# Experts chosen in three groups of token tiles, first expert weights loaded a stage earlier, first K and V projected in the second attention's prologue

### What does this kernel compute?

```python
def _L1_xattn_ref(x, context, Wq, Wk, Wv, Wo, bo):      # 8 heads of 64
    q, k, v = heads(x @ Wq), heads(context @ Wk), heads(context @ Wv)
    attn = softmax(einsum('bhnd,bhmd->bhnm', q, k) * 64 ** -0.5)
    return merge(attn @ v) @ Wo + bo

def _L1_ffn_ref(h, gate_w, expert_gate, expert_up, expert_down, shared...):   # 32 experts, 8 groups of 4
    scores = sigmoid(h @ gate_w.T)
    group_scores = scores.reshape(T, 8, 4).sum(-1)
    masked = scores * mask_of(top_k(group_scores, 4))    # 4 groups of 8
    topk_w, topk_i = top_k(masked, 8)                    # 8 experts
    combine[t, topk_i] = topk_w / clip(topk_w.sum(-1), 1e-12)
    for e in experts:                                    # every expert on every token
        out += combine[:, e] * ((silu(h @ wg[e].T) * (h @ wu[e].T)) @ wd[e].T)
    return out + shared_expert(h)
```

### Which lines change?

Second attention: K and V of batch 0 move from b = -1 to b = -4. `projected(b)` is the batch whose K and V are projected during b, and `projects(b)` says whether there is one; batch 1 and later stay where they were. The context of batch 0 is split by ScalarE and GpSimd between the two weight splits, Wk and context 0 are loaded ahead of Wq, and TensorE waits for the low part of Wv only at the first V projection. K of batch 0 is stacked by DMA ahead of the walk.

Token stage: 16 normalised tiles are kept instead of 4. Experts are chosen for tiles 0 to 7, 8 to 15 and 16 to 24 by the same chain of operations, each on its own group. VectorE does: normalise tiles 0 to 15, choose group 0, normalise tiles 16 to 24, choose group 1, choose group 2. The sigmoid reads the gate products from PSUM and is placed on ScalarE behind the copies of tile 10, tile 18 and tile 24. The copy of the logits is gone. The weights of expert 0 are loaded and split in the token stage.

```diff
+        def projected(b):
+            return 0 if b == -4 else b + 1
+
+        def projects(b):
+            return b == -4 or (b >= 0 and exists(b + 1))
...
-            sp.dma_start(wq[:, :, :], wq_dram).then_inc(loaded, 16)
             sp.dma_start(w_raw[:, :, :], wk_dram).then_inc(wk_loaded, 16)
             load_ctx(0)
+            sp.dma_start(wq[:, :, :], wq_dram).then_inc(loaded, 16)
...
+            for c in range(NCH):
+                stack_k(0, c)
...
             split_w(wk_s, wk_loaded)
             act.wait_ge(cleared, CLEARED)
+            split_ctx(0)
             split_w(wv_s, wv_loaded)
...
             def project_v(b, kc):
                 if kc == 0:
+                    if b == 0:
+                        pe.wait_ge(w_low, 2)
                     pe.wait_ge(k_low, NCH * b + 4)
...
-            pe.wait_ge(w_low, 2)
+            pe.wait_ge(w_low, 1)
...
-                    if h < NCH and exists(b + 1):
-                        project_k(b + 1, h)
+                    if h < NCH and projects(b):
+                        project_k(projected(b), h)
...
-                    if h >= 5 and exists(b + 1):
-                        project_v(b + 1, h - 5)
+                    if h >= 5 and projects(b):
+                        project_v(projected(b), h - 5)
...
-    R = 4
-    LT = 512 // E1
+    R, RN = 4, 16
+    CHUNKS = (slice(0, 8), slice(8, 16), slice(16, TT))
...
+        @block.sync
+        def _(sp):
+            sp.dma_start(first.w[:, :], w_dram[0]).then_inc(first.loaded, 16)
...
-            for k in range(TT):
-                if k >= R:
-                    dve.wait_ge(t_done, k + 1 - R)
+            def normalise(k):
+                if k >= RN:
+                    dve.wait_ge(t_done, k + 1 - RN)
...
+            def choose(n):
+                tiles = CHUNKS[n]
+                nt = tiles.stop - tiles.start
+                dve.wait_ge(score_ready, n + 1)
+                link(nc.vector.tensor_reduce(group[:, tiles, :], ...))
...
+            for k in range(RN):
+                normalise(k)
+            choose(0)
+            for k in range(RN, TT):
+                normalise(k)
+            choose(1)
+            choose(2)
...
+            pool.wait_ge(first.high, 1)
+            nc.gpsimd.tensor_tensor(first.w_s[1][:, :], first.w[:, :], first.w_s[0][:, :].bitcast(F32),
+                                    ALU.subtract).then_inc(first.low, 1)
...
+            def choose_scores(n):
+                tiles = CHUNKS[n]
+                act.wait_ge(l_done, tiles.stop)
+                nc.scalar.activation(score[:, tiles, :]..., ps_l[n % 2][...], ACT.Sigmoid).then_inc(score_ready, 1)
...
+                for n, tiles in enumerate(CHUNKS):
+                    if k == min(tiles.stop + 2, TT - 1):
+                        choose_scores(n)
+            act.wait_ge(first.loaded, 16)
+            nc.scalar.copy(first.w_s[0][:, :], first.w[:, :]).then_inc(first.high, 1)
...
-            split_w(0, 0, 0)
```

More of the change, by code:

```diff
@@ L820, in _ @@
                 for c in range(NCH):
-                    if exists(b + 1):
+                    if projects(b):
                         stack_k(b + 1, c)
@@ L897, in _ @@
                         add_bo(b - 1)
-                    if h == 5 and exists(b + 2):
+                    if h == 5 and exists(b + 2) and b + 2 >= 1:
                         split_ctx(b + 2)
@@ L992, in _ @@
                         reduce(n)
[L993 to L996, removed]
+                    if h == 0 and projects(b - 1):
+                        evacuate_v(projected(b - 1), 2)
+                    if 1 <= h <= NCH and projects(b):
+                        k_lower(projected(b), h - 1)
                     if head_exists(n - 1):
@@ L1017, in _ @@
                         add_out(b - 1)
-                    if h >= 6 and exists(b + 1):
-                        evacuate_v(b + 1, h - 6)
+                    if h >= 6 and projects(b):
+                        evacuate_v(projected(b), h - 6)
                     if h == 7:
@@ L1080, in _ @@
                     n = b * H + h
-                    if 1 <= h <= NCH and exists(b + 1):
-                        k_upper(b + 1, h - 1)
+                    if 1 <= h <= NCH and projects(b):
+                        k_upper(projected(b), h - 1)
                     if head_exists(n):
@@ L1088, in _ @@
                         copy_out(b - 1)
-                    if h == 4 and exists(b + 2):
+                    if h == 4 and exists(b + 2) and b + 2 >= 1:
                         split_ctx(b + 2)
@@ L1761, in _, with __init__, tokens_block @@
             peeled(nc.tensor, N_ST, tile)
-def tokens_block(nc, acc, x_s, comb, ident, stats, gate, lower):
-    R = 4
-    LT = 512 // E1
+class FirstExpert:
+    def __init__(self, nc, ctx):
+        m = Memory(nc, ctx, "fe")
+        W = 2 * DC * P + D
+        self.w = m.sb("w", [P, W])
+        self.w_s = [m.sb(f"w_s{i}", [P, W], F32R) for i in range(2)]
+        self.loaded, self.high, self.low = m.sem("loaded"), m.sem("high"), m.sem("low")
+def tokens_block(nc, acc, x_s, comb, ident, stats, gate, lower, first, w_dram):
+    R, RN = 4, 16
+    CHUNKS = (slice(0, 8), slice(8, 16), slice(16, TT))
     with ExitStack() as ctx:
@@ L1772, in tokens_block @@
         rstd = m.sb("rstd", [P, TT])
-        xn = [m.sb(f"xn{j}", [P, D]) for j in range(R)]
+        xn = [m.sb(f"xn{j}", [P, D]) for j in range(RN)]
         xf = [m.sb(f"xf{j}", [P, DC, P]) for j in range(R)]
-        logit = m.sb("logit", [P, TT, E1])
         score = m.sb("score", [P, TT, E1])
@@ L1788, in tokens_block, with chunk_of, logit_cols @@
         (stats_done, var_ready, sd_ready, xn_ready, t_done, high_ready,
-         low_ready, l_done, l_ready, score_ready, chain) = (
+         low_ready, l_done, score_ready, chain) = (
             m.sem(n) for n in ("stats_done", "var_ready", "sd_ready",
-                               "xn_ready", "t_done", "high_ready", "low_ready", "l_done", "l_ready",
+                               "xn_ready", "t_done", "high_ready", "low_ready", "l_done",
                                "score_ready", "chain"))
         block = ctx.enter_context(nc.Block())
+        def chunk_of(k):
+            return next(n for n, tiles in enumerate(CHUNKS) if k < tiles.stop)
+        def logit_cols(k):
+            n = chunk_of(k)
+            o = (k - CHUNKS[n].start) * E1
+            return ps_l[n % 2][:, o:o + E1]
+        @block.sync
+        def _(sp):
+            sp.dma_start(first.w[:, :], w_dram[0]).then_inc(first.loaded, 16)
         @block.vector
@@ L1808, in _ @@
             dve.wait_ge(stats_done, 2)
-            for k in range(TT):
-                if k >= R:
-                    dve.wait_ge(t_done, k + 1 - R)
-                nc.vector.tensor_scalar(xn[k % R][:, :], acc[:, k, :], mv[:, k, 0:1], rstd[:, k:k + 1],
+            def normalise(k):
+                if k >= RN:
+                    dve.wait_ge(t_done, k + 1 - RN)
+                nc.vector.tensor_scalar(xn[k % RN][:, :], acc[:, k, :], mv[:, k, 0:1], rstd[:, k:k + 1],
                                         ALU.subtract, ALU.mult).then_inc(xn_ready, 1)
[L1815 to L1819, removed]
@@ L1822, in _ @@
[L1822 to L1828, removed]
@@ L1829, in _ @@
[L1829 to L1850, removed]
@@ L1851, in _ @@
-            link(nc.vector.reciprocal(den_inv[:, :], den[:, :]))
-            nc.vector.tensor_tensor(comb[:, 0:E1, :].rearrange("p e t -> p t e"), score[:, :, :],
-                                    den_inv[:, :].unsqueeze(2).to_broadcast([P, TT, E1]), ALU.mult)
-            nc.vector.memset(comb[:, E1, :], 1.0)
+            def choose(n):
+                tiles = CHUNKS[n]
+                nt = tiles.stop - tiles.start
+                dve.wait_ge(score_ready, n + 1)
+                link(nc.vector.tensor_reduce(group[:, tiles, :], score[:, tiles, :].rearrange("p t (g e) -> p t g e", g=G1),
+                                             AX.X, ALU.add))
+                of_j = group[:, tiles, :].unsqueeze(2).to_broadcast([P, nt, G1, G1])
+                of_i = group[:, tiles, :].unsqueeze(3).to_broadcast([P, nt, G1, G1])
+                nc.vector.tensor_tensor(more[:, tiles, :, :], of_j, of_i, ALU.is_gt)
+                link(nc.vector.tensor_tensor(same[:, tiles, :, :], of_j, of_i, ALU.is_equal))
+                ties = same[:, tiles, :, :].rearrange("p t i j -> p t (i j)")
+                link(nc.vector.tensor_tensor(ties, ties, lower[:, :].unsqueeze(1).to_broadcast([P, nt, G1 * G1]), ALU.mult))
+                link(nc.vector.tensor_tensor(more[:, tiles, :, :].rearrange("p t i j -> p (t i j)"),
+                                             more[:, tiles, :, :].rearrange("p t i j -> p (t i j)"),
+                                             same[:, tiles, :, :].rearrange("p t i j -> p (t i j)"), ALU.add))
+                link(nc.vector.tensor_reduce(g_rank[:, tiles, :], more[:, tiles, :, :], AX.X, ALU.add))
```

(59 more changed lines are left out.)

### Where does the old version spend its time?

How to read it: one execution, slowest core, us unless ns; L and a number is a source line. 1 busy time by engine, 2 the same in 40 slices (tenths; PEclk the granted TensorE clock), 3 DMA queues, 4 the chain that set the end, 5 groups by cost and what they waited for, 6 DMA issues and landing times. The chain is left out here.

```text
span 2589.3 us, 52426 instructions
## 1 busy us (share of the span) xinstructions
PE 2352.2 (91%) x18157; PEld 2093.0 (81%) x18157; DVE 1653.3 (64%) x3945; ACT 1166.9 (45%) x2326; POOL 1200.3 (46%) x1175
## 2 busy tenths in 40 slices
PE   4699999997179995999999999859999999999999
PEld 2488888886179994888888888749999999999998
DVE  5477777776458864777777766555555555555555
ACT  2355555554157763555555555423333333333332
POOL 4344444443510005778778776523333343334343
PEclk9799999997589997999999999779999999999999
DMA  4555445542257643233333322000000000000001
GB/s 132 139 116 116 113 113 116 120 107 85 90 184 246 221 163 109 72 79 78 78 76 78 79 73 62 17 25 13 18 12 18 12 18 12 18 12 14 17 12 51
DMA packets 140218, 201.83 MB, mean 78 GB/s; under 512 B 43850, under 2 KB 121362, under 8 KB 134418
## 3 DMA queue, kind: packets, MB, share of 16 engines
q1 hardware_dynamic: 120530, 163.72, 23.2%
q0 software_dynamic: 19520, 35.91, 5.0%
HBM read 106.49 MB, written 23.59 MB: 50 GB/s over the span
## 5 line engine op out<-in xcount | busy, mean ns | idle before, releaser
L1968 POOL TENSOR_TENSOR e_hid_s<-e_hid,e_hid_s 128x512 fp32r<-128x512 f32 (+1 forms) x231 | 271.3, 1175 | 536.9 <-ACT e_hid_s L2028 536.9
L1997 DVE TENSOR_TENSOR e_hid<-e_sg,e_ps_u 128x512 f32<-128x512 f32 (+1 forms) x231 | 145.6, 630 | 384.8 <-ACT e_sg L2021 320.7
L872 POOL TENSOR_SCALAR a_prob<-a_prob,a_row_inv 100x361 f32<-100x361 f32 x256 | 307.1, 1201 | 138.7 <-DVE a_row_inv L920 131.3
L61 PE MATMUL e_ps_g<-all_x_s,e_w_s 128*128 128x512 f32 (+1 forms) x1386 | 325.5, 370 | 31.0 <-POOL e_w_s L1960 31.0
L1981 DVE SCALAR_TENSOR_TENSOR all_acc<-e_ps_d,e_wt,all_acc 128x256 f32<-128x256 f32 x825 | 343.1, 476 | 1.2 <-PE e_ps_d L61 1.2
L61 PEld LDWEIGHTS e_ps_d<-e_w_s,e_hid_s 128*128 128x128 f32 x2475 | 325.3, 190 | 12.2 <-POOL e_hid_s L1968 2.1
L61 PE MATMUL e_ps_d<-e_w_s,e_hid_s 128*128 128x256 f32 x2475 | 332.5, 282 | 1.4 <-POOL e_hid_s L1968 1.4
L61 PE MATMUL e_ps_u<-all_x_s,e_w_s 128*128 128x512 f32 (+1 forms) x1386 | 319.9, 366 | 0.0
L352 DVE TENSOR_REDUCE a_neg_max<-a_ps_e 100x1 f32<-100x361 f32 x512 | 248.1, 525 | 68.4 <-PE a_ps_e L565 67.5
L2028 ACT CAST e_hid_s<-e_hid 128x512 fp32r<-128x512 f32 (+1 forms) x231 | 132.9, 575 | 338.2 <-DVE e_hid L1997 224.3
L61 PEld LDWEIGHTS e_ps_g<-all_x_s,e_w_s 128*128 128x128 f32 x1386 | 241.0, 190 | 54.4 <-POOL e_w_s L1960 31.1
(11 more groups left out here) (216 smaller groups left out, 4299.9 us busy)
## 6 DMA issues: line engine op xcount, KB each, us to landing
w_w<-in_w SPq DMA_DIRECT2D x40, 1024.0 KB, 6.6
a_ks<-a_kl SPq DMA_DIRECT2D x256, 90.5 KB
a_ks<-a_kt_s SPq DMA_DIRECT2D x256, 90.2 KB, 3.1
e_w<-in_we SPq DMA_DIRECT2D x33, 384.0 KB, 3.0
a_ctx<-in_ctx POOLq DMA_DIRECT2D x32, 361.0 KB, 3.5
a_ks<-a_kt_s POOLq DMA_DIRECT2D x128, 90.2 KB, 2.8
a_ctx<-in_ctx SPq DMA_DIRECT2D x32, 361.0 KB, 3.5
a_qs<-q_parts SPq DMA_DIRECT2D x96, 100.0 KB, 4.2
```

The lines of the kernel that those rows point to most:

```text
L61: ins = nc.tensor.matmul(out, x, y, start=first and n == 0, stop=last and n == len(parts) - 1)
L872: nc.gpsimd.tensor_scalar(prob[n % 6][:, 0:NK], prob[n % 6][:, 0:NK], row_inv[:, b % 2, h:h + 1], None, ALU.mult).then_inc(n_ready, 1)
L1968: nc.gpsimd.tensor_tensor(hid_s[q][1][:, 0:cols], hid[q][:, 0:cols], hid_s[q][0][:, 0:cols].bitcast(F32), ALU.subtract).then_inc(hid_low, 1)
L1997: nc.vector.tensor_tensor(hid[q][:, 0:cols], sg[q][:, 0:cols], ps_u[q][:, 0:cols], ALU.mult).then_inc(hid_ready, 1)
```

### How long did it take before?

| | |
|---|---|
| median of 3 runs | 2594.37 us (2592.94 to 2599.17) |
| the profiled execution's own time | 2591.4 us |
| its span | 2589.3 us |
| mean granted TensorE clock | 0.948 |
| busy: TensorE | 2352.2 us (91%) |
| busy: VectorE | 1653.3 us (64%) |
| busy: ScalarE | 1166.9 us (45%) |
| busy: GpSimd | 1200.3 us (46%) |

### What did the forecast say?

TensorE was taken to bound both long loops, with the change acting where it idles or half idles. Token stage about 14.5 us and attention prologue about 5 us, summed as 19 us off, gave 2575.5 us, between 2569 and 2582.

### Did it help?

The edit hardly moved the run time (-0.41%).

The changed kernel takes 2583.26 us (median of 6 runs, 2581.27 to 2589.66) against 2594.12 us (6 runs): a ratio of 0.9959, 95% interval 0.9945 to 0.9972, or some 10.6 us, where 19 were forecast. The profiled execution took 2588.28 us with a span of 2586.5 us. Two traces can't be laid over each other by their absolute times: the stages ahead of the second attention, which the change leaves alone, took 4.9 us longer in this one. So every stage is counted from its own begin.

What follows compares the result with a forecast made beforehand.

Steps and rivals of the forecast that it cites:

- the token stage: Between TensorE's last gate product and the first expert product: choosing in three groups and early weights together save about 14.5 us.
- the attention prologue: Second attention, before the first scores: K and V of batch 0 move earlier, first scores at about 1011, about 5 us saved.
- the chain ending earlier: Token stage, VectorE's choice of experts: the last group ends at about 1702.8 us, 9.3 us earlier than now.
- the early weights: Token stage, behind the choice: expert weights are already split, so of 6.2 us some 5 go.
- the length of the three chains: Token stage, VectorE: a chain for 8 or 9 tiles takes some 8.5 to 9.3 us.
- The stall of TensorE: Token stage: tile 16 is normalised late, TensorE stalls about 4.4 us, its last product slips to about 1692.5 us.
- Q slip by some 4 us: Attention prologue: V comes ahead of the second batch's transposition and VectorE empties V first, so Q slips some 4 us.
- The route to a slower kernel: Attention loop: less lead of Q and gathers costs 0.8 us per batch, 26 us, ending at 2601 us; slower chance 0.02.

### Why was the prediction wrong?

The prediction had the direction right and the size wrong: 19 us forecast, 10.6 measured, and 2583.26 us where it allowed 2582 at most. It put 14.5 us on the token stage and 5 us on the attention prologue (which make 19.5, of which it took 19). Apart, they gave 8.8 us (ratio 0.9966, 0.9949 to 0.9983) and about 1 us (ratio 0.9996, 0.9984 to 1.0008, no difference that these runs can tell).

**The main cause of the gain** is the token stage, 54.16 us instead of 63.84 from its begin to the first expert product. About 5.9 us of the 9.7 stand behind the chain of the choice: the first expert weights are loaded and split by then, and TensorE starts 0.3 us behind the chain instead of 6.2. Only 3.8 us come from the chain ending earlier, where 9.3 were forecast. With the early weights alone, and one chain as before, the stage took 59.4 us and the kernel 0.15% less (0.05 to 0.24). So the early weights alone take 4.5 us off the stage, and the three groups another 5.2 on top of them; the groups without the early weights were not run.

**The step that failed is the length of the three chains.** The forecast took 8.5 us for a group of 8 tiles and 9.3 for the 9, as a share of the 23.4 us for 25 tiles with a fixed part. They took 11.1, 12.0 and 10.2 us, some 7 us over the 26.3 of the forecast. Some 4.2 us of that come from GpSimd at work beside VectorE. With GpSimd's subtractions on the token tiles cut to 2 of 128 columns, the first two chains took 9.4 us each, and the same 128x512 operation 0.69 us instead of 1.10 to 1.22. But only 3.0 us of the 4.2 belong to these subtractions. The other 1.2 us are the last operation of the second chain, 1.88 us instead of 0.68, beside the split of the first expert weights; in that run the split met the third chain instead, which grew from 10.2 to 11.8 us. Before, the single chain began behind GpSimd's last tile and met none of it. The remaining 2.7 us are the fixed part of short operations, guessed too small: undisturbed, a chain for 8 tiles took 9.4 us, 1.9 over its share of 7.5, where the forecast added 1.0. The scores came 1.1 us earlier than forecast, and the stretch behind the chain and the one between the first two chains were together about 1 us shorter, so the stage ended 4.8 us later than forecast.

The section "Who interferes with whom" of the Trainium skill's page "SBUF — State Buffer" has VectorE operations with two inputs in SBUF contend with GpSimd operations that read SBUF, and `tensor_scalar` in a two-port mode with any, while `tensor_reduce` never does. The traces of the changed kernel and of the one with these subtractions cut agree: beside GpSimd, tensor_tensor went from 0.69 to 1.22 us and tensor_scalar from 0.20 to 0.56, and tensor_reduce stayed at 0.69.

**The stall of TensorE** before the seventeenth tile, which VectorE normalises only behind the first chain, was named and undersized: 7.2 us idle, 4.4 forecast, since that chain took 2.6 us longer. It does not bound the stage in itself; VectorE's own order does, with normalisation between the chains: from the first chain to the end of the last, VectorE never rests for longer than 0.54 us.

**The early weights** were forecast at 5 us and gave 5.9 behind the chain. But splitting them beside it costs: one operation of VectorE took 3.23 us instead of 1.82 with the early weights alone, and the stage became 4.5 us shorter and not 5.9.

**The attention prologue** was forecast at 5 us by the first scores alone. They do come 3.3 us earlier, comparing traces in which the Q projection took the same 5.67 us (42.2 us from the stage's begin before, 39.0 in the changed kernel). The forecast had Q slip by some 4 us behind V; it slipped by 7.2 (21.5 to 28.7 us from the stage's begin).

What was missed is the next wait. The context of batch 1 is still split at its old place, on GpSimd behind Q's low part and a gather, and K of batch 1 needs it right behind the first scores. TensorE waited 1.24 us, and ran the first 9 us at a granted clock of 0.50 instead of 1.00; the scores began at that clock, before the wait. Between the Q projection and the scores TensorE was now busy for 0.7 of 4.7 us, where before it projected K and V of batch 0 and then scored at full clock. The first batch took 22.2 to 22.7 us up to its ninth head instead of 20.5, and 2.1 of the 3.3 us were given back there. With 30 filler products that kept TensorE busy up to the scores, and the scores at full clock, it still took 21.6 us; with that context split early it took 20.5, though the scores began at the lower clock, and the stage up to its last output projection was 2.1 us shorter than with the new prologue alone. So the wait costs more than the clock. The times of whole runs are too coarse to show this, so it rests on one trace of each kernel (two of the changed attention, 674.34 and 674.49 us up to that projection).

**The route to a slower kernel**, a slower rhythm in all 32 batches, did not occur: from the ninth head to the last output projection the changed kernel took 612.8 us, and the kernel before 612.4.

The whole kernels scatter by 2 to 12 us between runs, part of it in stages that nobody touched (4.9 us between the two profiled executions), so a part of 2 us is seen only by stage.

### What carries over to other kernels?

Cutting a chain of small operations into groups so as to hide it pays only for what is really hidden: price the pieces by their fixed part, and ask which engine works beside them now that did not before. When work is moved forward in a software pipeline, ask what the next batch needs at the new time: its own preparation has to move too. Loading and splitting a stage's first operands in the stage ahead was the surest part, and it should stand where it meets no operation of the critical engine.

### What did the runs show of the hardware?

Beside a memset on GpSimd of 5.43 us a 128x25 tensor_scalar on VectorE took 3.63 us, and both ended together; with GpSimd idle it took 0.18 us.

In the kernel before, TensorE worked through all 25 tiles of the token stage without a gap at the lower of its two levels, 1.2 GHz. This stretch, all of it busy, had a granted clock of 0.50 (length, then busy us and number of instructions of TensorE, its weight loads, VectorE, ScalarE and GpSimd, then the granted clock, the DMA share and GB/s):

```profile
1660.00:1687.30 27.30, 27.30 (x140) 27.18 (x138) 8.42 (x19) 15.59 (x46) 17.20 (x24) 0.50 0.00 1
```

These are fp32 transposes and products of 32 columns, at 1.17 us for a tile. A busy TensorE was thus no sign of full clock here; what raises it in such a stage was not tried. In four traces with the changed attention and no fillers, the same Q projection, behind the same K and V projections and 0.55 us of idle time, took 5.67 us twice and 3.06 us twice, at granted clocks of 0.50 and 1.00. So the clock at which a short stretch runs differs from run to run.
